# Adding indirect DMAs for the gathers of the second mixture, onto a residual normalised ahead

## The chip, the cores and the metric

The kernel runs on one core of one Trainium2 chip. The metric is the device time of one launch in microseconds, as a median of several runs. TensorE (PE in the profile) multiplies matrices, VectorE (DVE), ScalarE (ACT) and gpsimd (POOL) work on vectors, SyncE (SP) issues plain DMAs, and gpsimd also issues the indirect ones.

## The reference, cut to what matters

The input is 8 batches of 512 tokens of 128 channels. Four stages follow each other, each of the form x + layernorm(stage(layernorm(x))): a memory recurrence, a mixture of experts, a state-space scan, and a second mixture of experts. The last one is the one that the change touches:

```python
xn = layernorm(x) * gamma + beta
probs = softmax(xn @ router_w.T)                  # 8 experts
topk_p, topk_i = top_k(probs, 2)
dense_gate = zeros(N, 8).at[arange(N), topk_i].add(topk_p)
out = 0
for e in range(8):
    gate, up = split((xn * dense_gate[:, e]) @ gate_up_w[e].T)
    out = out + (silu(gate) * up) @ down_w[e].T
stage = x + out                                    # x here: layernorm of the whole's x
result = x_whole + layernorm(stage)
```

So for each token the stage's result is a residual (the normalised input of the stage) plus the outputs of two experts, and a layer norm of that sum is added to the whole's x.

## The kernel before

A token lies on a partition: 4096 tokens are 32 tiles of 128, four tiles (TPB) to a batch. `xres` holds x, `big[0]` to `big[3]` are four arrays of 32 tiles each, and `f_res` is `big[3]` seen as tiles.

**The second mixture** sorts tokens by expert. The tokens are in two shares of four batches (16 tiles) each. For a share DVE finds the two experts of each token and the row that each copy gets in a sorted list (`row_of[:, k, t]`, k is 0 for the first choice and 1 for the second). DVE scales the rows by the first gain into `xe[0]` (`big[0]`), ScalarE by the second gain into `xe[1]` (`big[1]`, L1739). Gpsimd scatters them to `sorted_rows` in DRAM by indirect DMAs, one for each tile and choice (L1081). Behind that the experts run over 40 tiles a share, 80 in all: SyncE loads four tiles at a time, TensorE, ScalarE and DVE make the rows, and SyncE stores four at a time to `made_rows` (L1297). The stores raise the semaphores made0 and made1.

**The gathers** (`gather_gpsimd`, L1089 to L1094) are also indirect DMAs of gpsimd, one for each tile and choice, 64 for the mixture. Those of the first share start when its last row is stored, while the experts work on the second share; those of the second share start behind the last store. A gather brings 128 rows of 512 bytes from `made_rows` over the spent `xe[k]` and raises the semaphore `back{b}` of its batch by 16. The first mixture has its own gathers by the same function, and raised each `back{b}` by 128.

**The end** is a pipeline over batches (`moe1_vector` and `moe1_scalar`, from L1708). ScalarE makes the residual `f_res` of a batch from `xres` by scale and shift for each token (`layer_norm`, L867, four activations) and raises x_normed. DVE waits for that and for the batch's 8 gathers, adds `xe[0]` and `xe[1]` to `f_res` (L1716), and takes statistics and moments (`stats` L156, `moments` L164 to L167). ScalarE takes the root (L1751), DVE the reciprocal and the shift (L1722, L1723), ScalarE normalises `f_res` in place (L867 again), DVE adds it to `xres` (L1729), and SyncE stores the batch to the output. In program order DVE handles statistics of batch s, then the reciprocal of s-1, then the last add of s-2. ScalarE's residual of batch s+1 stands ahead of the root of s; those of batches 0 and 1 stand right behind the experts' loop.

Of the kernel before, what the change touches and what calls it, by code (L numbers as in the profile page):

```python
# [15 lines left out]
ALU = mybir.AluOpType  # L16
# [4 lines left out]
BATCH, SEQ, H = 8, 512, 128  # L21
TOKENS = BATCH * SEQ
TILES = TOKENS // P
TPB = SEQ // P
# [6 lines left out]
SHARE_B = (0, 4, 8)  # L31
SHARE_T = tuple(b * TPB for b in SHARE_B)
SHARE_SLOTS = tuple(2 * n * TPB + EXPERTS for n in SHARES)
SLOTS = sum(SHARE_SLOTS)
SLOT_AT = (0, SHARE_SLOTS[0])
# [50 lines left out]
def build(nc, x_d, packed_d, up0_d, down0_d, up1_d, down1_d, out_d):  # L86
    ctx = ExitStack()
    with ctx:
        def sb(name, shape, dt=F32):
            return ctx.enter_context(nc.sbuf_tensor(name, shape, dt))  # L90

        def sem(name):
            return ctx.enter_context(nc.semaphore(name))


        xres = sb("xres", [P, TILES, H])
# [44 lines left out]
        def sg(name):  # L141
            if name not in S:
                S[name] = sem(name)
            return S[name]
# [4 lines left out]
        def vdo(v, i):  # L149

            i.then_inc(v_step, cv.one())
            v.wait_ge(v_step, cv.now)
# [710 lines left out]
        def layer_norm(dst, src, b, twice=False):  # L863

            by, add = (rstd2, shift2) if twice else (rstd, shift)
            for t in range(b * TPB, (b + 1) * TPB):
                i = nc.scalar.activation(dst[:, t, :], src[:, t, :], ACT.Identity, bias=add[:, t:t + 1],  # L867
                                         scale=by[:, t:t + 1])
            return i
# [15 lines left out]
        rows_d, made_d = [in_dram("sorted_rows")] * 2, [in_dram("made_rows")] * 2  # L885
# [14 lines left out]
        row_of = sb("row_of", [P, 2, TILES], I32)  # L900
# [18 lines left out]
        def turned(n, b):  # L919
            return xt_all[:, b * SEQ:(b + 1) * SEQ] if n == 0 else xb[:, b % 2]  # L920
# [16 lines left out]
        def route_slot_scalar(act, n, s, asked, share):  # L937

            if s < BATCH:
                act.wait_ge(sg("rstd_ready"), asked)  # L940
                layer_norm(rows_of[n], xres, s, twice=(n == 1)).then_inc(sg("xa_ready" if n == 0 else "rows_normed"), 1)
            if 1 <= s <= BATCH:
                b = s - 1
                act.wait_ge(sg("xa_turned"), n * BATCH + b + 1)
                if n == 1 and b >= 2:
                    act.wait_ge(sg("lg_done"), n * BATCH + b - 1)
                nc.scalar.activation(turned(n, b), bank[:, T0 + b % 2, :], ACT.Identity).then_inc(sg("xb_ready"), 1)
                if b == RANK_AT - 1:
                    share(0)
                if b == BATCH - 1:  # L950
                    share(1)
# [137 lines left out]
        def gather_gpsimd(pool, n, dst, flow):  # L1089


            def gather(h, t):
                for k in range(2):
                    nc.gpsimd.indirect_dma_start(  # L1094
                        dst[k][:, t, :], None, made_d[n][h][:, :],
                        bass.IndirectOffsetOnAxis(ap=row_of[:, k, t:t + 1], axis=0)
                    ).then_inc(sg(f"back{t // TPB}"), 16)

            for h in range(2):
                for q in range(2):  # L1100
                    pool.wait_ge(sg(f"made{q}"), 16 * (n * SLOTS + SLOT_AT[h] + SHARE_SLOTS[h]) // 8)
                for t in range(SHARE_T[h], SHARE_T[h + 1]):
                    gather(h, t)
                    done = t + 1 - SHARE_T[1]
                    if done in AHEAD:
                        flow(AHEAD.index(done))
            for s in range(len(AHEAD), BATCH + 1):
                flow(s)
# [80 lines left out]
        def has(s, lag):  # L1189
            return not isinstance(s, int) or 0 <= s - lag < SLOTS  # L1190

        def need(eng, name, value, base=0):


            if not isinstance(value, int) or value > 0:
                eng.wait_ge(sg(name), base + value)
# [49 lines left out]
        def experts_scalar(act, n):  # L1246
            at0 = n * SLOTS

            def slot(s, m, r):
                if has(s, 0):  # L1250
                    need(act, "x_turned", s + 1, at0)
                    need(act, "gu_done", s - 1, at0)
                    nc.scalar.activation(xT2[:, m % 2, :], bank[:, XT + m % 2, 0:P], ACT.Identity).then_inc(sg("xT_in"), 1)  # L1253
                if has(s, 1):
                    o = (m - 1) % 2
                    need(act, "gu_done", s, at0)
                    need(act, "hb_ready", s - 2, at0)
                    nc.scalar.activation(sgb[:, o, :], bank[:, GU + o, 0:MID], ACT.Silu).then_inc(sg("silu_ready"), 1)  # L1258
                if has(s, 2):
                    o = m % 2  # L1260
                    need(act, "h_turned", s - 1, at0)
                    need(act, "y_done", s - 3, at0)
                    nc.scalar.activation(hTb[:, o, :], bank[:, HT + o, 0:MID], ACT.Identity).then_inc(sg("hT_in"), 1)  # L1263

            tiles_on(act, slot)
# [104 lines left out]
        f_res = tiles(big[3])  # L1370
# [301 lines left out]
        xe = [tiles(big[0]), tiles(big[1])]  # L1672
# [32 lines left out]
        def share_batches(h):  # L1705
            return range(SHARE_B[h], SHARE_B[h + 1])

        def moe1_vector(v):  # L1708
            experts_vector(v, 1)
            for s in range(BATCH + 2):  # L1710
                if s < BATCH:
                    four = slice(s * TPB, (s + 1) * TPB)
                    v.wait_ge(sg(f"back{s}"), 2 * 16 * 2 * TPB)
                    v.wait_ge(sg("x_normed"), s + 1)
                    for k in range(2):
                        vdo(v, nc.vector.tensor_tensor(f_res[:, four, :], f_res[:, four, :], xe[k][:, four, :], ALU.add))  # L1716
                    stats(v, f_res, s)
                    last_asked[s] = moments(v, s * TPB, (s + 1) * TPB)
                if 0 <= s - 1 < BATCH:
                    four = slice((s - 1) * TPB, s * TPB)  # L1720
                    v.wait_ge(sg("std_ready"), s)
                    vdo(v, nc.vector.reciprocal(rstd[:, four], var2[:, four]))  # L1722
                    nc.vector.tensor_tensor(shift[:, four], neg_mean[:, four], rstd[:, four], ALU.mult  # L1723
                                            ).then_inc(sg("last_scale"), 1)
                if s >= 2:
                    four = slice((s - 2) * TPB, (s - 1) * TPB)
                    n_normed[0] += 1
                    v.wait_ge(sg("normed"), n_normed[0])
                    nc.vector.tensor_tensor(xres[:, four, :], xres[:, four, :], f_res[:, four, :], ALU.add).then_inc(sg("x_out"), 1)  # L1729

        def moe1_scalar(act):
            def share(h):
                tl, of, _ = share_of(h)
                act.wait_ge(sg("key_ready"), h + 1)
                nc.scalar.activation(of(pr), of(key), ACT.Exp).then_inc(sg("pr_ready"), 1)
                act.wait_ge(sg("rows_ready"), 2 + h + 1)
                for b in share_batches(h):
                    for t in range(b * TPB, (b + 1) * TPB):
                        i = nc.scalar.activation(xe[1][:, t, :], rows1[:, t, :], ACT.Identity, scale=gain[:, 1, t:t + 1])  # L1739
                    i.then_inc(sg("xe1_ready"), 1)  # L1740

            flow_scalar(act, "scan", f_res,
                        lambda s, asked: route_slot_scalar(act, 1, s, asked, share), ROUTE_LAG)
            experts_scalar(act, 1)
            for s in range(-1, BATCH + 1):
                if s + 1 < BATCH:
                    layer_norm(f_res, xres, s + 1).then_inc(sg("x_normed"), 1)
                if 0 <= s < BATCH:
                    four = slice(s * TPB, (s + 1) * TPB)
                    act.wait_ge(sg("var_ready"), last_asked[s])  # L1750
                    nc.scalar.activation(var2[:, four], var[:, four], ACT.Sqrt).then_inc(sg("std_ready"), 1)  # L1751
                if s >= 1:
                    act.wait_ge(sg("last_scale"), s)
                    layer_norm(f_res, f_res, s - 1).then_inc(sg("normed"), 1)
# [4 lines left out]

        def moe1_gpsimd(pool):  # L1760
            scatter_gpsimd(pool, 1, xe, lambda s: flow_gpsimd(s, True))
            gather_gpsimd(pool, 1, xe, lambda s: None)

        def moe1_sync(sync):
            sync.wait_ge(sg("y_out"), SLOTS)
# [142 lines left out]
```

## Time and profile before

| | us |
|---|---|
| median of 3 runs | 1162.76 |
| lowest and highest | 1162.42, 1163.83 |
| the profiled execution | 1161.71 |
| its span | 1159.9 |
| second mixture: from its first scatter to the last store's issue | 909.7 to 1104.65 |
| gathers of the first share | 1039.52 to 1079.2 |
| gathers of the second share | 1107.58 to 1148.3 |

The span is the time between the first and last recorded instruction; the execution's own time has 1.8 us around it. The profile has a page, with the chain of work that ended last by share, and views of the trace: the chain in order of time, a timeline for each engine, the busy time in a stretch, and the durations of one line's instructions. A row of gpsimd's indirect DMA is the time in which gpsimd prepares it; its data lands later, and the time from the issue to the landing is listed apart.

### The profile page before, as it was taken

Reading aid. Unit: us, or ns where it says so; the run is one execution under the profiler, and the core shown is the slowest. Engines: PE = TensorE matmul, PEld = TensorE weight load, DVE = VectorE, ACT = ScalarE, POOL = GpSimd, SP = SyncE. Lnnn points to the kernel's source line nnn. Section 1 sums busy time; section 2 is a strip of 40 time slices with the busy share of each in tenths; the row PEclk is TensorE's granted clock in tenths of the full one; section 3 lists DMA queues with packets and bytes.
Section 4 is the critical chain, followed back from the end, with each engine's and each line's share of the span. In section 5 each row is a group of like instructions: output and inputs, shape, how many; then the busy total and the mean of one; then the engine's idle time right before and its main releaser. Section 6 shows DMA issues by size and latency. Waiting matters only on the chain.

```text
span 1159.9 us, 16028 instructions
## 1 busy us (share of the span) xinstructions
PE 775.0 (67%) x3624; PEld 431.2 (37%) x3625; DVE 744.1 (64%) x2094; ACT 554.4 (48%) x1281; POOL 564.7 (49%) x616
## 2 busy tenths in 40 slices
PE   3664898348959999435638888888844208999900
PEld 2322565145536666312203333333314205666600
DVE  5577887584513333658749999999969652333363
ACT  1241111473225555236766666666646314555572
POOL 3003332350776054387307666666657477317164
PEclk9695555657979999858869999999975558999955
DMA  9200000000124244410000000000000013324322
GB/s 342 90 1 1 1 0 1 0 1 1 51 80 118 82 114 111 149 32 25 3 1 0 1 1 0 0 0 0 0 0 1 19 52 116 96 79 126 85 75 79
DMA packets 69855, 56.03 MB, mean 48 GB/s; under 512 B 5680, under 2 KB 65072, under 8 KB 69168
## 3 DMA queue, kind: packets, MB, share of 16 engines
q1 hardware_dynamic: 61328, 35.18, 10.1%
q0 software_dynamic: 8192, 16.79, 5.3%
q10 hardware_dynamic: 288, 3.54, 0.7%
q8 instruction: 17, 0.28, 0.1%
q14 instruction: 30, 0.25, 0.1%
HBM read 29.27 MB, written 26.21 MB: 48 GB/s over the span
## 4 chain that ended last, share of the span: by engine, by line
PE 36%; POOL 20%; DVE 18%; issue 15%; ACT 6%; DMA 3%; DVEq 0%; POOLq 0%; SPq 0%; ACTq 0%
PE bank L1222 12%; PE bank L1240 6%; POOL big L1094 5%; POOL sorted_rows L1081 5%; DVE scratch L1547 4%; POOL scratch L1620 3%; PE bank L1232 3%; POOL rstd L182 3%; DVE scratch L1573 2%; PE bank L1638 2%; DVE st L156 2%; PE bank L1217 2%; ACT big L867 2%; PE bank L345 1%; PE bank L359 1%
## 5 line engine op out<-in xcount | busy, mean ns | idle before, releaser
L1620 POOL TENSOR_TENSOR scratch<-scratch 128x512 f32<-128x512 f32 x128 | 162.4, 1269 | 112.0 <-DVE scratch L1547 109.3
L1094 POOL DMA_INDIRECT big<-made_rows,row_of x128 | 125.6, 981 | 181.8 <-DMA made_rows<-scratch 140.9
L1276 DVE TENSOR_TENSOR scratch<-scratch,bank 128x256 f32<-128x256 f32 x160 | 67.4, 421 | 207.5 <-ACT scratch L1258 206.5
L1638 PE MATMUL bank<-scratch,pk 128*128 128x512 f32 x256 | 149.6, 668 | 34.7 <-POOL scratch L1620 23.6
L1222 PE MATMUL bank<-experts_up,scratch 128*128 x320 | 168.9, 610 | 0.0
L1081 POOL DMA_INDIRECT sorted_rows<-big,row_of x128 | 123.6, 966 | 80.8 <-issue 37.8
L1547 DVE TENSOR_TENSOR_SCAN scratch<-bank,scratch 128x512 f32<-128x512 f32 x128 | 156.0, 1219 | 0.5
L182 POOL TENSOR_TENSOR rstd<-var,pow_c 128x4 f32<-128x4 f32 (+1 forms) x73 | 83.9, 1149 | 85.1 <-DVE var L167 52.9
L1258 ACT ACTIVATE scratch<-bank 128x256 f32<-128x256 f32 x160 | 61.5, 384 | 97.7 <-PE bank L1222 97.7
L1596 ACT ACTIVATE scratch<-bank 128x512 f32<-128x512 f32 x128 | 76.2, 595 | 63.3 <-POOL scratch L1620 61.4
L1240 PE MATMUL bank<-experts_down,scratch 128*128 x640 | 98.8, 277 | 0.2
L1593 ACT ACTIVATE bank<-big,scratch 128x512 f32 (+1 forms) x128 | 87.9, 686 | 17.6 <-DVE scratch L1547 17.6
L1573 DVE TENSOR_TENSOR scratch<-big,bank 128x512 f32<-128x512 f32 x128 | 85.7, 670 | 5.8 <-PE bank L1653 5.7
L1240 PEld LDWEIGHTS bank<-experts_down,scratch 128*128 128x128 f32 x640 | 84.0, 191 | 1.6 <-issue 0.5
L1232 PEld LDWEIGHTS bank<-pk,scratch 128*128 128x128 f32 x320 | 43.8, 142 | 96.4 <-issue 62.6
L1638 PEld LDWEIGHTS bank<-scratch,pk 128*128 128x128 f32 x256 | 44.1, 203 | 86.1 <-POOL scratch L1620 67.4
L867 ACT ACTIVATE big<-big,shift,rstd 128x128 f32<-128x128 f32 x128 | 52.4, 482 | 44.8 <-POOLq L192 44.4
L1217 PE MATMUL bank<-pk,scratch 128*128 128x128 f32 x160 | 45.2, 283 | 41.4 <-DMA scratch<-sorted_rows 39.1
L1253 ACT ACTIVATE scratch<-bank 128x128 f32<-128x128 f32 x160 | 44.4, 278 | 54.0 <-PE bank L1217 39.0
L971 PE MATMUL bank<-pk,big 128*128 128x128 f32 x64 | 17.8, 433 | 77.6 <-DVE big L1680 41.8
L1232 PE MATMUL bank<-pk,scratch 128*128 128x128 f32 x320 | 62.3, 276 | 6.3 <-issue 5.7
L1263 ACT ACTIVATE scratch<-bank 128x256 f32<-128x256 f32 x160 | 60.6, 379 | 8.0 <-PE bank L1232 7.9
(259 smaller groups left out, 1469.1 us busy)
## 6 DMA issues: line engine op xcount, KB each, us to landing
scratch<-sorted_rows SPq DMA_DIRECT2D x40, 256.0 KB, 2.9
made_rows<-scratch SPq DMA_DIRECT2D x40, 256.0 KB, 2.2
sorted_rows<-zeros SPq DMA_DIRECT2D x2, 2560.0 KB, 24.8
experts_up<-up ACTq DMA_DIRECT2D x1, 2304.0 KB, 10.3
xres<-x SPq DMA_DIRECT2D x4, 512.0 KB, 9.2
sorted_rows<-big,row_of POOLq DMA_INDIRECT x128, 2.2
big<-made_rows,row_of POOLq DMA_INDIRECT x128, 2.6
experts_up<-up SPq DMA_DIRECT2D x1, 2048.0 KB, 9.0
```

Source lines behind the costliest of these rows:

```text
L182: nc.gpsimd.tensor_tensor(rstd[:, lo:hi], var[:, lo:hi], pow_c[:, lo:hi], ALU.pow).then_inc(p_step, cp.one())
L1081: nc.gpsimd.indirect_dma_start(rows_d[n][h][:, :], bass.IndirectOffsetOnAxis(ap=row_of[:, k, t:t + 1], axis=0), src[k][:, t, :], None).the ...
L1094: nc.gpsimd.indirect_dma_start(dst[k][:, t, :], None, made_d[n][h][:, :], bass.IndirectOffsetOnAxis(ap=row_of[:, k, t:t + 1], axis=0)).the ...
L1222: nc.tensor.matmul(bank[:, GU + o, :], xT2[:, o, :], experts_up[:, e, :], start=True, stop=True).then_inc(sg("gu_done"), 1)
L1232: i = nc.tensor.transpose(bank[:, HT + o, c * P:(c + 1) * P], hb[:, o, c * P:(c + 1) * P], ident)
L1240: i = nc.tensor.matmul(bank[:, YB + o, 0:H], hTb[:, o, c * P:(c + 1) * P], experts_down[:, e, c, :], start=(c == 0), stop=(c == 1))
L1547: nc.vector.tensor_tensor_scan(sta[:, p], da[:, p], db[:, s % 4], 0.0, ALU.mult, ALU.add).then_inc(sg("state_ready"), 1)
L1573: nc.vector.tensor_tensor(db[:, s % 4], at_b(dt, b), bank[:, BB + s % 2, :], ALU.mult).then_inc(sg("db_ready"), 1)
L1593: nc.scalar.activation(da[:, s % 2], at_b(dt, b), ACT.Exp, scale=neg_a[:, 1, s:s + 1]).then_inc(sg("da_ready"), 1)
L1596: nc.scalar.activation(cs[:, s % 2], bank[:, CB + s % 2, :], ACT.Identity).then_inc(sg("cs_ready"), 1)
L1620: nc.gpsimd.tensor_tensor(yc[:, s % 4], sta[:, s % 2], cs[:, s % 2], ALU.mult).then_inc(sg("yc_ready"), 1)
L1638: nc.tensor.matmul(bank[:, Y_B, :], ident, yc[:, s % 4], start=(s == 0), stop=(s == STATE - 1)).then_inc(sg("y_summed"), 1)
```

## The change

The gathers of the second mixture don't write over `xe[k]` any more but add to `f_res` in the DMA (`compute_op=ALU.add`). `f_res` must then hold the residual before the first of them, so ScalarE makes it for all eight batches ahead of the experts' loop. DVE's two adds for each batch go, and DVE waits for the 8 DMAs of a batch alone. Two adds to the same bytes must not overlap, so the second choice of a batch waits in gpsimd's program until the first choice has landed (`back{b}` at 16 * 3 * TPB = 192: 128 from the first mixture, and 64 from 4 DMAs), and the gathers are issued in another order, in which the next batch's first choice lies between.

```diff
--- before.py
+++ after.py
@@ -1710,10 +1710,7 @@
             for s in range(BATCH + 2):
                 if s < BATCH:
                     four = slice(s * TPB, (s + 1) * TPB)
-                    v.wait_ge(sg(f"back{s}"), 2 * 16 * 2 * TPB)
-                    v.wait_ge(sg("x_normed"), s + 1)
-                    for k in range(2):
-                        vdo(v, nc.vector.tensor_tensor(f_res[:, four, :], f_res[:, four, :], xe[k][:, four, :], ALU.add))
+                    v.wait_ge(sg(f"back{s}"), 16 * 4 * TPB)
                     stats(v, f_res, s)
                     last_asked[s] = moments(v, s * TPB, (s + 1) * TPB)
                 if 0 <= s - 1 < BATCH:
@@ -1741,10 +1738,10 @@
 
             flow_scalar(act, "scan", f_res,
                         lambda s, asked: route_slot_scalar(act, 1, s, asked, share), ROUTE_LAG)
+            for b in range(BATCH):
+                layer_norm(f_res, xres, b).then_inc(sg("x_normed"), 1)
             experts_scalar(act, 1)
-            for s in range(-1, BATCH + 1):
-                if s + 1 < BATCH:
-                    layer_norm(f_res, xres, s + 1).then_inc(sg("x_normed"), 1)
+            for s in range(BATCH + 1):
                 if 0 <= s < BATCH:
                     four = slice(s * TPB, (s + 1) * TPB)
                     act.wait_ge(sg("var_ready"), last_asked[s])
@@ -1759,7 +1756,29 @@
 
         def moe1_gpsimd(pool):
             scatter_gpsimd(pool, 1, xe, lambda s: flow_gpsimd(s, True))
-            gather_gpsimd(pool, 1, xe, lambda s: None)
+            add_gpsimd(pool)
+
+        def add_gpsimd(pool):
+
+            def add(h, b, k):
+                if k == 0:
+                    pool.wait_ge(sg("x_normed"), b + 1)
+                else:
+                    pool.wait_ge(sg(f"back{b}"), 16 * 3 * TPB)
+                for t in range(b * TPB, (b + 1) * TPB):
+                    nc.gpsimd.indirect_dma_start(
+                        f_res[:, t, :], None, made_d[1][h][:, :],
+                        bass.IndirectOffsetOnAxis(ap=row_of[:, k, t:t + 1], axis=0), compute_op=ALU.add
+                    ).then_inc(sg(f"back{b}"), 16)
+
+            for h in range(2):
+                for q in range(2):
+                    pool.wait_ge(sg(f"made{q}"), 16 * (SLOTS + SLOT_AT[h] + SHARE_SLOTS[h]) // 8)
+                for b in share_batches(h):
+                    add(h, b, 0)
+                    if b > SHARE_B[h]:
+                        add(h, b - 1, 1)
+                add(h, SHARE_B[h + 1] - 1, 1)
 
         def moe1_sync(sync):
             sync.wait_ge(sg("y_out"), SLOTS)
```

How this moves instructions shows at three places. On gpsimd, the gathers at the end of its program; before (made0 and made1 are the stores of the experts' rows, in the brackets is what an instruction waits for):

```order
L1094 DMA big<-made_rows,row_of 128x128 [waits made1,made0]
L1094 DMA big<-made_rows,row_of 128x128 x31
L1094 DMA big<-made_rows,row_of 128x128 [waits made1,made0]
L1094 DMA big<-made_rows,row_of 128x128 x31
L88 UNCONDITIONAL_BRANCH
```

The same place now, for the last share's end:

```order
L1769 DMA big<-made_rows,row_of 128x128 [waits x_normed]
L1769 DMA big<-made_rows,row_of 128x128 x3
L1769 DMA big<-made_rows,row_of 128x128 [waits back6]
L1769 DMA big<-made_rows,row_of 128x128 x3
L1769 DMA big<-made_rows,row_of 128x128 [waits back7]
L1769 DMA big<-made_rows,row_of 128x128 x3
L88 UNCONDITIONAL_BRANCH
```

The count is the same; the 64 are cut into sixteen groups of four, and each group of a second choice waits for a semaphore that gpsimd's own earlier DMAs raise.

On ScalarE, the place between the second share's scaling (now L1736) and the experts' loop (L1253 is its first line):

```order
-L1735 ACTIVATE scratch<-scratch 128x128
-L1739 ACTIVATE big<-big,gain 128x128 x16
+L1732 ACTIVATE scratch<-scratch 128x128
+L1736 ACTIVATE big<-big,gain 128x128 x16
+L867 ACTIVATE big<-xres,shift,rstd 128x128 x32
 L1253 ACTIVATE scratch<-bank 128x128 x2
```

The 32 activations that make the residual are new there, and the groups of four and eight behind the experts' loop are gone.

On DVE, the first batches behind the experts' loop:

```order
-L1716 TENSOR_TENSOR big<-big 128x512 x2
-L156 BN_STATS st<-big 128x6 x4
-L164 BN_AGGR mv<-st 128x2 x4
-L166 TENSOR_SCALAR neg_mean<-mv 128x4
-L167 TENSOR_SCALAR var<-mv 128x4
...
+L156 BN_STATS st<-big 128x6 x4
+L164 BN_AGGR mv<-st 128x2 x4
+L166 TENSOR_SCALAR neg_mean<-mv 128x4
+L167 TENSOR_SCALAR var<-mv 128x4
```

The pair of adds at the head of each batch is gone, eight times; the rest keeps its order.

## Rows read from the trace of the kernel before

**Rows 1.** The page's chain that ended last: shares of the span by engine.

```profile
PE 36%; POOL 20%; DVE 18%; issue 15%; ACT 6%; DMA 3%; DVEq 0%; POOLq 0%; SPq 0%; ACTq 0%
```

**Rows 2.** Chain in order of time, last 55 us: start us, us, engine and line.

```profile
1104.65 2.17 DMA made_rows<-scratch
...
1147.37 2.58 DMA big<-made_rows,row_of
...
1151.42 0.88 DVE st L156 x4
```

**Rows 3.** Timeline of gpsimd: start us, us, engine line op; idle before in brackets.

```profile
1107.58 0.94 POOL L1094 DMA_INDIRECT big<-made_rows,row_of  x1 [28.36 <-DMA made_rows<-scratch]
1108.82 1.40 POOL L1094 DMA_INDIRECT big<-made_rows,row_of  x1 [0.30 <-issue]
...
1120.56 1.05 POOL L1094 DMA_INDIRECT big<-made_rows,row_of  x1 [0.30 <-issue]
...
1130.65 1.17 POOL L1094 DMA_INDIRECT big<-made_rows,row_of  x1 [0.30 <-issue]
...
1140.86 1.22 POOL L1094 DMA_INDIRECT big<-made_rows,row_of  x1 [0.30 <-issue]
1142.38 0.94 POOL L1094 DMA_INDIRECT big<-made_rows,row_of  x1 [0.30 <-issue]
```

**Rows 4.** Busy time by engine in the tail; DMA queues there, last column engines' share.

```profile
1107.50:1150.00 42.50, 0.00 (x0) 0.00 (x0) 22.04 (x96) 20.69 (x56) 31.29 (x32) 0.50 0.31 81
...
q0 software_dynamic: 1024, 2.10, 20.1%
q1 hardware_dynamic: 2640, 1.31, 10.6%
```

**Rows 5.** Timeline of DVE (batches 4 to 7), then line L1716: min/median/max ns.

```profile
1119.37 1.42 DVE L1716 TENSOR_TENSOR big<-big 128x512 f32<-128x512 f32 x2 [0.48 <-DMA big<-made_rows,row_of]
...
1139.84 1.42 DVE L1716 TENSOR_TENSOR big<-big 128x512 f32<-128x512 f32 x2 [6.36 <-DMA big<-made_rows,row_of]
1141.29 0.87 DVE L156 BATCH_NORM_STATS2 st<-big 128x6 f32<-128x128 f32 x4
...
1143.05 0.69 DVE L1729 TENSOR_TENSOR xres<-xres,big 128x512 f32<-128x512 f32 x1
1149.97 1.42 DVE L1716 TENSOR_TENSOR big<-big 128x512 f32<-128x512 f32 x2 [6.24 <-DMA big<-made_rows,row_of]
...
L1716 DVE TENSOR_TENSOR big<-big x16: 683/692/694, 1105.1 to 1150.7; 128x512 f32<-128x512 f32 x16
```

**Rows 6.** Timeline of ScalarE ahead of the experts; line L867 at the end: min/median/max ns.

```profile
911.46 1.63 ACT L867 ACTIVATE big<-big,shift,rstd 128x128 f32<-128x128 f32 x4
913.00 1.64 ACT L867 ACTIVATE big<-xres,shift,rstd 128x128 f32<-128x128 f32 x4
...
939.49 4.78 ACT L1739 ACTIVATE big<-big,gain 128x128 f32<-128x128 f32 x16 [11.95 <-DVE row_of L1053]
962.07 0.28 ACT L1253 ACTIVATE scratch<-bank 128x128 f32<-128x128 f32 x1 [17.80 <-PE bank L1217]
...
L867 ACT ACTIVATE big<-xres,shift,rstd x32: 477/478/483, 1103.3 to 1135.6; 128x128 f32<-128x128 f32 x32
```

**Rows 7.** Lines of gather and scatter: min/median/max ns, then us to landing.

```profile
L1094 POOL DMA_INDIRECT big<-made_rows,row_of x64: 940/944/1404, 1039.5 to 1147.4; - x64
...
DMA to landing us min/median/max: 2.5/2.5/3.4
...
L1081 POOL DMA_INDIRECT sorted_rows<-big,row_of x64: 954/958/1177, 909.7 to 996.6; - x64
...
DMA to landing us min/median/max: 2.2/2.2/3.2
```

**Rows 8.** Busy time without gathers beside the experts, and with them.

```profile
1000.00:1020.00 20.00, 19.11 (x101) 12.24 (x99) 7.05 (x23) 10.50 (x34) 0.00 (x0) 1.00 0.27 79
1040.00:1060.00 20.00, 18.98 (x100) 12.18 (x99) 7.05 (x22) 10.52 (x33) 15.13 (x17) 1.00 0.44 114
```

## The prediction

> **What bounds the kernel now.** I read four views in this order. First the page's chain by engine [rows 1]: over the whole span TensorE carries 36% of it, but gpsimd is second with 20%. A share over the span says nothing of the last stage, so second the chain in order of time there [rows 2]. The last tile of the experts is stored at 1104.65 us; from 1107.58 to 1149.97 the chain is nothing but gathers, one after the other, and after them DVE's two adds (L1716), the statistics and what hangs on them. Third, gpsimd's timeline [rows 3]: a gather is 0.94 us busy and the next starts 1.25 us after it, whatever the data do. 32 of them (the second share: 16 tiles, two experts each) stand between the last store and the end. So this stage is bound by how fast gpsimd issues gathers, not by their bytes: in it DVE is busy 22.04 of 42.50 us, ScalarE 20.69, TensorE not at all, and the DMA engines 31% [rows 4]. Fourth, DVE's rows of the last batch [rows 5]: only what DVE and ScalarE do after the last landing (1149.95) is on the path, about 10 us.
>
> **Part 1, the adds leave DVE.** Sixteen adds of 128x512, 692 ns each in the median [rows 5], go: 11.1 us of DVE. Those of batches 0 to 6 run while gpsimd still issues gathers, and DVE then waits for landings: 0.48 us before batch 4, 6.36 and 6.24 us before batches 6 and 7 [rows 5]. Only batch 7's two are on the path. They start at 1149.97, and the statistics start at 1151.42: **-1.45 us**. What follows them keeps its order on DVE and ScalarE, and so its length.
>
> **Part 2, normalising the residual ahead.** Its 32 ScalarE activations move from the tail to the place between the second share's scaling (L1739) and the experts. Four of them take 1.63 to 1.65 us and the next four start 1.54 us later [rows 6], so the 32 take 8 x 1.55 = 12.4 us, and 32 x 0.478 = 15.3 us if nothing overlapped. At that place ScalarE idles 17.80 us, until 962.07 [rows 6], since the first rows of the experts are still being scattered. Ahead of them nothing waits for ScalarE: the scaling that gpsimd's scatter needs is issued before. So this costs **0**; it would cost the excess if the cover were under 15.3 us. At the tail DVE's waits for batches 4 to 7 ended with landings and not with these 32 [rows 5], so their removal there gives nothing.
>
> **Part 3, the order of the gathers and the new waits.** The count stays 64 and all stay on gpsimd's queue. The order within a share becomes: first choice of a batch (4), first choice of the next (4), second choice of the first (4), and so on. Gpsimd now waits before each second choice until the first choice of the same tiles has landed; everything queued behind that is gathers, and DVE waits for these. The last gather of the first choice is issued 5 issues before the second choice starts, 5 x 1.25 = 6.2 us, and a gather lands 2.5 us after its issue, 3.4 at most [rows 7]. So the waits are over when they are reached: **0**, with 3.7 us to spare. The last batch still ends with the 32nd gather. Batch 6 ends with gather 28 instead of 24, at 1142.38 + 2.5 = 1144.9 (if issues cost what they did), and its own work on DVE without the adds is 1143.74 - 1141.29 = 2.5 us [rows 5], done at 1147.4, ahead of batch 7's landing at 1149.95: hidden, by 2.5 us. The waits on x_normed are met some 80 us before.
>
> **Part 4, the price of a gather that adds.** The trace has no adding DMA, so this term is unknown and is bounded in two pieces. *Issue.* The 32 issues of the second share are on the path one by one; those of the first share are not, as 28.36 us of idle time stand behind them [rows 3]. The number of rows and indices is the same. The nearest rows are the two directions of the indirect DMA: 958 ns for a scatter, 944 for a gather [rows 7]. Whatever the direction changes in the work of a row costs 14 ns, and I take one such step: 32 x 0.014 = **+0.45 us**. The lower bound is 0. The upper: as if each adding gather were prepared like two plain ones, one for the rows to be added and one for the rows that they are added to, +0.944 x 32 = +30.2 us. I take the value near the lower end, since the one change of form that the trace shows, the direction, moved the row by 1.5%. *Landing.* Scatter 2.2, gather 2.5 [rows 7]: I take their difference, **+0.3 us**, once, since only the last landing is on the path; the upper end is a second landing after the first, +2.5. The engines' time is no bound: the plain gathers took 20.1% of the 16 engines in 42.5 us [rows 4], 0.27 us of an engine for each 1.25 us issue, and 10.6% is other traffic, so an adding one would have to cost over four times that to be what sets the pace.
>
> The first share's gathers run beside the experts. TensorE was busy 18.98 us in 20 with plain gathers beside it, and 19.11 without [rows 8]: nothing to lose or win there unless the extra read stretches the loads of the experts' rows, which I price at 0. The granted clock there is 1.00, the full 2.4 GHz, and no TensorE work moves; in the tail TensorE is idle.
>
> Where the adding form is concerned, the Trainium skill speaks against this change. Row first: the plain gather's issue row lasts 944 ns, and no row splits it. "GPSIMD Engine Reference", section "When to use GPSIMD", states that two of the engine's cores write the descriptors, one the reads and the other the writes; "Collectives: The Full Stack", section "The bandwidth ceiling: the fold count and why AG ≠ RS ≠ AR", states that an add in the DMA path needs two source reads and emits two read descriptors where a copy emits one. By both, the core that writes the reads has twice the work, and the issue row could reach twice its length; by my rows it stays. The sum would then be rival A's, of +14.0 to +30.7 us, instead of -0.7.
>
> **The sum**, against the profiled execution (span 1159.9 us, its own time 1161.71, the median of three runs 1162.76, so 1.05 more than the profiled one): -1.45 + 0 + 0 + 0.45 + 0.3 = -0.7 us. The span would be 1159.2, and the median 1162.76 - 0.7 = **1162.1 us**. The adding gathers may give the little back that the adds save: the whole gain that is for sure is 0.12%.
>
> **Rivals.**
> *A. The issue grows, as an add concerns two sets of rows* (slower, the other side of a forecast of no change). Place: each of the 32 issues behind the last store. It decides from (1.45 - 0.3)/32 = 36 ns on 944; from (2.33 + 1.15)/32 = 109 ns the kernel is measurably slower. If half of the issue time is for naming the rows, and doubles: +0.472 x 32 = 15.1, with -1.45 + 0.3: +14.0, 1176.7 us. If all of it: +30.2, and the first share's gathers, now 32 x 1.888 + 31 x 0.30 = 69.7 us from 1039.52, end at 1109.2, after the 1107.58 at which the second share began, +1.6: 1193.5 us. For it: a gather that adds has to reach its destination twice, and the issue row is nearly all of the pace. Against: the two directions of the indirect DMA differ by 14 ns only, so the row seems to hold much that doesn't depend on what is done with each row of the tile.
> *B. The landing is a second round trip*, +2.5 in place of +0.3 and +0.45: 1162.76 - 1.45 + 0.45 + 2.5 = 1164.3. Still no wait in gpsimd's queue, as 5.0 is under 6.2. For it: the destination must be read before it is written. Against: both reads can start together.
> *C. The stretched gathers vanish* (faster). Four of the 32 issues ran 1.40, 1.05, 1.17 and 1.22 us [rows 3], each some 1 us after DVE began a batch, as at 1119.37 and 1139.84 [rows 5]; together 1.06 us over 0.944. If DVE's adds did that, and the adding form costs nothing: -1.45 - 1.06 = -2.5, 1160.3 us. Against: the statistics run at the same moments, and they stay.
> *D. ScalarE's early block isn't hidden*, because the experts' rows come sooner or the activations run longer; 32 x 0.478 = 15.3 under 17.80 speaks against it. At 1 us over: 1163.1, the same within the measurement.
>
> **How the numbers follow.** A measurement of this kernel can tell about 0.2%, 2.33 us: under 1160.4 is faster, over 1165.1 slower. My forecast's case (issue longer by under 109 ns, landing by under 1 us): 45%; B 4%; D 1%; these are "same", 50%. C 5%, and "faster" is no more, as even it barely gets there. A from 109 ns on has 45%: 32% up to 1180, 13% above. The range goes from C's 1160.3 to 1180.0: it leaves out 13% above and 3% below, which is less than 2 in 10, and it can't end lower without cutting A at its half-way price. For the likeliest case alone the range is 1160.3 to 1165.1.
>
> **What would show it.** The gathers' row of the second share: 0.94 to 1.00 us busy and 1.25 to 1.3 apart if I'm right; over 1.05 busy is A. Their landing: 2.8 us, or 5.0 in B. No idle time of gpsimd on its own landings between first and second choices. ScalarE's 32 activations between 944.3 and 956.7, and the first row of the experts on ScalarE still at 962. DVE's statistics of batch 7 right at the last landing, and 8.5 us from the landing to the span's end, where it was 9.95. The prediction is wrong if the pace of the gathers changes by more than 0.1 us, or if a landing exceeds 6.2 us, so that gpsimd waits in its own queue.

## The result and the profile after

| | before | changed |
|---|---|---|
| median, us | 1162.61 (1162.42 to 1163.83, 4 runs) | 1179.46 (1177.83 to 1182.57, 4 runs) |
| the profiled execution, us | 1161.71 | 1177.83 |
| its span, us | 1159.9 | 1176.0 |

The ratio is 1.0146, with a 95% interval from 1.0124 to 1.0168: the changed kernel is slower by 16.9 us (1.5%), and the interval leaves no doubt of the sign. I had forecast no measurable change, 1162.1.

The chain of waits in order of time, of the changed kernel, over the last 77 us (start us, us, what), answers to [rows 2]:

```profile
1098.71 2.19 DMA made_rows<-scratch
1100.90 6.02 issue
1106.91 1.54 POOL big L1769
...
1164.27 3.23 DMA big<-made_rows,row_of
1167.52 0.88 DVE st L156 x4
...
1172.61 0.69 DVE xres L1726
```

The chain follows the wait back to the store before the last, 1098.71, and calls the rest "issue". The line of the stores shows that the last of them goes out at 1104.0:

```profile
L1297 SPq DMA_DIRECT2D made_rows<-scratch x16: 378/391/397, 1001.2 to 1104.0; - x16
```

From 1106.91 on the chain is the gathers (L1769 now), as it was from 1107.58, but the last of them starts at 1164.27 instead of 1147.37. The adds of DVE are gone between landing and statistics.

Line L1769 of the changed kernel (minimum, median, maximum in ns; then who waited; then the time to landing) answers to [rows 7]:

```profile
L1769 POOL DMA_INDIRECT big<-made_rows,row_of x64: 1534/1542/1615, 1039.0 to 1164.3; - x64
...
  DVE st L156: 48.3, 4
...
DMA to landing us min/median/max: 3.2/3.3/4.4
```

Each of the 64 takes 1542 ns where a plain one took 944: +598 ns. Gpsimd's timeline answers to [rows 3]:

```profile
1096.38 1.54 POOL L1769 DMA_INDIRECT big<-made_rows,row_of  x1 [0.30 <-issue]
1106.91 1.54 POOL L1769 DMA_INDIRECT big<-made_rows,row_of  x1 [8.99 <-issue]
1108.76 1.54 POOL L1769 DMA_INDIRECT big<-made_rows,row_of  x1 [0.30 <-issue]
...
1121.69 1.54 POOL L1769 DMA_INDIRECT big<-made_rows,row_of  x1 [0.30 <-issue]
...
1132.77 1.58 POOL L1769 DMA_INDIRECT big<-made_rows,row_of  x1 [0.31 <-issue]
...
1158.71 1.54 POOL L1769 DMA_INDIRECT big<-made_rows,row_of  x1 [0.31 <-issue]
...
1164.27 1.54 POOL L1769 DMA_INDIRECT big<-made_rows,row_of  x1 [0.30 <-issue]
```

Three things stand in it. First, the gathers at 1121.69 and 1158.71 open groups of a second choice (batches 4 and 7), so they wait for an earlier landing, and the gap before them is 0.30 and 0.31 us, as before the others: gpsimd never stood in its own queue. Second, the first share ends at 1097.9 and still has 9.0 us of idle time behind it, of the 28.4 that it had. Third, the pace in the second share is 1.85 us where it was 1.25.

The sum over the two profiled executions closes.

| term | us |
|---|---|
| the second share starts earlier, 1106.91 for 1107.58 | -0.67 |
| first to last issue, 57.36 for 39.79 (31 x 0.598 = 18.54, less about 1.0 of stretched gathers that don't recur) | +17.57 |
| last landing, 3.23 for 2.58 | +0.65 |
| DVE's two adds of batch 7 | -1.45 |
| from the statistics to the end, 8.48 for 8.48 | 0.00 |
| span, 1176.0 - 1159.9 | +16.10 |

Of the first term, 0.39 us was there before the first moved instruction on ScalarE: the second share's scaling starts at 939.10 where it was 939.49.

Busy time in the tail of the changed kernel, and its DMA queues there (from 1107 to 1166), answer to [rows 4]:

```profile
1107.50:1166.00 58.50, 0.00 (x0) 0.00 (x0) 11.25 (x64) 10.52 (x29) 48.85 (x32) 0.50 0.37 57
...
q0 software_dynamic: 4464, 2.03, 28.9%
```

DVE and ScalarE are down to half of what they did, which is what the change takes from them, and apart from the 1.45 us of batch 7 it is worth nothing here: neither set the pace. The queue of the gathers takes 28.9% of the DMA engines' time, so the data path isn't full either. Gpsimd is busy for 48.85 of 58.50 us.

Beside the experts, the same stretch as in the second line of [rows 8]:

```profile
1040.00:1060.00 20.00, 19.06 (x101) 12.23 (x101) 7.05 (x22) 10.57 (x35) 16.64 (x12) 1.00 0.52 102
```

The DMA engines' share is 0.52 where it was 0.44, and TensorE is as busy as before (19.06 and 18.98 us). From the experts' first copy on ScalarE to their last store it is 142.6 us in both kernels. The adding gathers of the first share cost the experts nothing.

### The profile page after: what moved, and what is told of

Its sections match the earlier page's. It is cut to its first block, busy times and chain, and to the rows that moved or that the text cites. A ratio compares the mean times of both kernels' runs of the same rounds, so it can differ in the third digit from the quotient of the medians.

```text
span 1176.0 us, 16004 instructions
## 1 busy us (share of the span) xinstructions
PE 774.8 (66%) x3624; PEld 431.2 (37%) x3625; DVE 732.9 (62%) x2078; ACT 554.5 (47%) x1281; POOL 602.9 (51%) x616
## 4 chain that ended last, share of the span: by engine, by line
PE 35%; POOL 22%; DVE 18%; issue 16%; ACT 6%; DMA 3%; POOLq 0%; DVEq 0%; SPq 0%; ACTq 0%
PE bank L1222 12%; PE bank L1240 6%; POOL sorted_rows L1081 5%; POOL big L1769 4%; DVE scratch L1547 4%; POOL scratch L1620 3%; PE bank L1232 3%; POOL rstd L182 3%; POOL big L1094 3%; DVE scratch L1573 2%; PE bank L1638 2%; DVE st L156 2%; PE bank L1217 2%; ACT big L867 2%; PE bank L345 1%
## 5 line engine op out<-in xcount | busy, mean ns | idle before, releaser
L1769 POOL DMA_INDIRECT big<-made_rows,row_of x64 | 98.9, 1545 | 69.5 <-issue 69.5
L1094 POOL DMA_INDIRECT big<-made_rows,row_of x64 | 64.1, 1002 | 92.2 <-DMA made_rows<-scratch 70.2
L867 ACT ACTIVATE big<-big,shift,rstd 128x128 f32<-128x128 f32 x128 | 52.4, 482 | 44.5 <-POOLq L192 44.1
```

The costliest lines, as they stand in the source:

```text
L1094: nc.gpsimd.indirect_dma_start(dst[k][:, t, :], None, made_d[n][h][:, :], bass.IndirectOffsetOnAxis(ap=row_of[:, k, t:t + 1], axis=0)).the ...
L1769: nc.gpsimd.indirect_dma_start(f_res[:, t, :], None, made_d[1][h][:, :], bass.IndirectOffsetOnAxis(ap=row_of[:, k, t:t + 1], axis=0), comp ...
```

## Experiments

Two theories were open for the 598 ns. F: the adding form makes the issue longer, whatever is around it. O: it is the order, the new waits, or `f_res` as the destination. The kernels of a group ran beside the kernel before on the same chip; the median of that kernel was 1162.27 us in the first group (e1 to e4, 25 runs) and 1163.53 in the second (e5 to e8, 10 runs).

**e1_plain_new_order.** The changed kernel without the add.

```diff
-                        bass.IndirectOffsetOnAxis(ap=row_of[:, k, t:t + 1], axis=0), compute_op=ALU.add
+                        bass.IndirectOffsetOnAxis(ap=row_of[:, k, t:t + 1], axis=0)
```

> The changed kernel with its 64 gathers as plain ones: same order, same waits, same destination, no add in the DMA (so the two experts' outputs aren't summed onto the residual: that part of the computation is left out). Theory F (the adding form alone makes the issue longer): the gathers' rows fall from 1.54 us back to 0.944, 1.25 apart, landing 2.5 instead of 3.3, and the time is that of the kernel before less DVE's two adds of batch 7, 1162.6 - 1.45 = 1161.2 us; if DVE's adds were also what stretched four gathers, 1160.1. Theory O (the order, the new waits or the destination, which other DMAs and ScalarE have just used, make the issue longer): rows stay near 1.54 and the time near 1178 to 1179.

Line L1769 in it:

```profile
L1769 POOL DMA_INDIRECT big<-made_rows,row_of x64: 943/947/987, 1038.3 to 1145.1; - x64
...
DMA to landing us min/median/max: 2.4/2.5/3.6
```

1160.40 us (10 runs), ratio 0.9983 (0.9973 to 0.9994). The issue is back at 947 ns with the same order, waits and destination, so O falls. The longest gather is 987 ns: the long ones of [rows 3] are gone here.

**e2_adds_old_order.** The other way round: the kernel before, with the adding form on the same 64 gathers and nothing else. They add onto the spent rows of `xe`, so the sums are not the reference's.

```diff
-                        bass.IndirectOffsetOnAxis(ap=row_of[:, k, t:t + 1], axis=0)
+                        bass.IndirectOffsetOnAxis(ap=row_of[:, k, t:t + 1], axis=0),
+                        **({"compute_op": ALU.add} if n == 1 else {})
```

> The kernel before, with nothing but the adding form put on the 64 gathers of its second mixture: old order, no new waits, DVE's adds and ScalarE's residual where they were (it adds onto the spent rows of xe, so the sums aren't the reference's). Theory F: rows of 1.54 us, 31 intervals of 1.85 instead of 1.25 (+18.5, less 1.06 if the stretched gathers don't recur), a landing later by 0.7: span 1159.9 + 18.1 to 19.2 = 1178 to 1179, time near 1180.5. Theory O: rows of 0.944 and 1162.6.

```profile
L1094 POOL DMA_INDIRECT big<-made_rows,row_of x64: 1533/1542/2046, 1039.7 to 1166.1; - x64
...
DMA to landing us min/median/max: 3.2/3.2/4.6
```

1181.23 us (2 runs), ratio 1.0156 (1.0136 to 1.0177), and the median issue is again 1542 ns. F stands by an edit in both directions. With DVE's adds back, some gathers are stretched again, up to 2046 ns.

**e3_first_share_adds.** Adding gathers in the first share only. The second has plain ones, into `xe`, with DVE's adds.

```diff
                     v.wait_ge(sg(f"back{s}"), 16 * 4 * TPB)
+                    if s >= SHARE_B[1]:
+                        v.wait_ge(sg("x_normed"), s + 1)
+                        for k in range(2):
+                            vdo(v, nc.vector.tensor_tensor(f_res[:, four, :], f_res[:, four, :], xe[k][:, four, :], ALU.add))
...
+                if h == 1:
+                    for t in range(SHARE_T[1], SHARE_T[2]):
+                        plain(t)
+                    break
```

> The changed kernel for the first share (32 adding gathers beside the experts), the kernel before for the second (32 plain gathers into xe and DVE's adds), with the residual made ahead for all. If only the 32 issues behind the last store are on the path: rows of 1.54 in the first share, ended near 1098 and hidden, rows of 0.944 in the second, and 1162.6 within 1 us. Rival: adding gathers beside the experts slow the loads and stores of the experts' rows; the last store comes later than 1104.65 less the start of the experts, and the time is over 1163.6.

```profile
L1773 POOL DMA_INDIRECT big<-made_rows,row_of x32: 1532/1542/1617, 1041.6 to 1099.0; - x32
...
L1780 POOL DMA_INDIRECT big<-made_rows,row_of x32: 943/947/1043, 1109.8 to 1148.9; - x32
```

1162.83 us (10 runs), ratio 1.0004 (0.9994 to 1.0013): the same as before. 32 gathers that are 598 ns longer, 19 us of gpsimd in all, cost nothing where 28 us of idle time stand behind them. The second share has plain issues of 947 ns and the old pace. So the loss of the changed kernel is that of the 32 behind the last store, as its trace says. The rival was that adding gathers hold up the experts. From their first copy to their last store it is 143.3 us in this trace, 0.8 more than before; the changed kernel has the same gathers there and takes 142.6, so the 0.8 us is not put down to them, and its cause is open.

**e4_ahead_only.** The kernel before, with only the residual made ahead.

```diff
+            for b in range(BATCH):
+                layer_norm(f_res, xres, b).then_inc(sg("x_normed"), 1)
             experts_scalar(act, 1)
-            for s in range(-1, BATCH + 1):
-                if s + 1 < BATCH:
-                    layer_norm(f_res, xres, s + 1).then_inc(sg("x_normed"), 1)
+            for s in range(BATCH + 1):
```

> The kernel before, with only ScalarE's 32 activations for the residual moved ahead of the experts. My prediction's part 2: hidden in ScalarE's idle 17.8 us, the experts start when they did, 1162.6 within 0.5 us. Rival: the block delays the first copies of the experts on ScalarE or the scatter, +1 to +5 us.

ScalarE's timeline in it:

```profile
941.05 4.78 ACT L1739 ACTIVATE big<-big,gain 128x128 f32<-128x128 f32 x16 [11.96 <-DVE row_of L1053]
945.73 12.40 ACT L867 ACTIVATE big<-xres,shift,rstd 128x128 f32<-128x128 f32 x32
963.47 0.28 ACT L1253 ACTIVATE scratch<-bank 128x128 f32<-128x128 f32 x1 [5.34 <-PE bank L1217]
```

1163.57 us (10 runs), 1.3 above the median of its group, ratio 1.0008 (0.9997 to 1.0018). The interval reaches from no difference to 2.1 us, so the times alone don't show a cost of 0; the trace does more. The block takes 12.40 us and 5.34 of the 17.80 us of cover are left. From L1739 to the first copy of the experts it is 22.42 us, where [rows 6] have 962.07 - 939.49 = 22.58. This execution's span is 1.2 us longer, but it was already 1.56 us late at L1739, ahead of the edit. So the trace shows no cost at the place of the block.

**e5_plain_64_rows, e6_adds_64_rows, e7_adds_32_rows.** They price a row in both forms, in the changed kernel; the upper partitions are left out.

```diff
-                        f_res[:, t, :], None, made_d[1][h][:, :],
-                        bass.IndirectOffsetOnAxis(ap=row_of[:, k, t:t + 1], axis=0), compute_op=ALU.add
+                        f_res[0:64, t, :], None, made_d[1][h][:, :],
+                        bass.IndirectOffsetOnAxis(ap=row_of[0:64, k, t:t + 1], axis=0)
```

e6 is this with `compute_op=ALU.add`, e7 the same with 32 for 64.

> The changed kernel with plain gathers of 64 rows each instead of 128 (the upper 64 partitions get nothing and nothing is added: left out). It gives the price of a row in the plain form: at 128 rows the issue row is 944 ns. If the issue is all per row, 472 ns; if it is all fixed, 944; I expect some 700 (half and half).

> The same with adding gathers of 64 rows (upper 64 partitions left out). Theory R (the extra 598 ns are work for each row, 4.7 ns a row): 299 ns above e5_plain_64_rows. Theory S (a fixed cost of another form of instruction): 598 ns above it.

> The same with adding gathers of 32 rows (96 partitions left out). Theory R and a straight line through 128 and 64 rows: the issue row falls by half of what it fell from 128 to 64. Theory S: the part that doesn't fall keeps 598 ns. It also shows the fixed part of the adding form.

Line L1769 of e5:

```profile
L1769 POOL DMA_INDIRECT big<-made_rows,row_of x64: 893/900/1013, 1039.9 to 1145.5; - x64
...
DMA to landing us min/median/max: 2.2/2.4/3.2
```

Of e6:

```profile
L1769 POOL DMA_INDIRECT big<-made_rows,row_of x64: 1404/1413/1537, 1040.3 to 1161.9; - x64
...
DMA to landing us min/median/max: 2.8/2.9/4.1
```

Of e7:

```profile
L1769 POOL DMA_INDIRECT big<-made_rows,row_of x64: 1337/1352/1522, 1040.3 to 1160.1; - x64
```

The last two columns are the packets of the gathers' queue in the second share, divided by its 32 gathers:

| rows in a gather | plain, ns | adding, ns | plain, packets | adding, packets |
|---|---|---|---|---|
| 128 | 947 (e1) | 1542 (changed kernel) | 32 (e1) | 144 (e2) |
| 64 | 900 (e5) | 1413 (e6) | 32 (e5) | 80 (e6) |
| 32 | | 1352 (e7) | | 48 (e7) |

Plain: 47 ns for 64 rows is 0.73 ns a row, and 853 ns are left for none. Adding: 129 ns for 64 rows is 2.02 a row and leaves 1284; from 64 to 32 rows it is 61 ns, 1.91 a row, so two straight pieces agree. What is left for no rows is an estimate, the line drawn on beyond the rows that were run; the plain one rests on two points. Theory R (all of the extra is work for each row) asked for 299 ns between e6 and e5, theory S (all of it is fixed) for 598: it is 513. By these lines the 595 ns between the forms at 128 rows are 431 fixed and 1.28 x 128 = 164 for the rows. The packets show one thing that the form changes: the queue shows one packet for each row of an adding gather and 16 more, and for a plain one 32, whether it has 128 rows or 64. That fits a part of the issue that grows with the rows; it doesn't explain the 431 ns. My guess of some 700 ns for e5 was wrong as well: nine tenths of a plain gather's issue don't depend on its rows. These three had one timed run each (1158.67, 1175.22 and 1173.20 us); only their issue rows and packets are used.

**e8_tail_by_tiles.** A version built on what the trace says of the tail: plain gathers in the old order and the residual ahead (e4), batch 6 finished before the wait for batch 7, and batch 7 added and measured tile by tile, each tile with a semaphore of its own.

```diff
-                    ).then_inc(sg(f"back{t // TPB}"), 16)
+                    ).then_inc(sg(f"late{t % TPB}" if n == 1 and t // TPB == BATCH - 1 else f"back{t // TPB}"), 16)
...
-                if s >= 2:
-                    four = slice((s - 2) * TPB, (s - 1) * TPB)
+                for b in ((BATCH - 3, BATCH - 2) if s == BATCH - 1 else (s - 2,) if s >= 2 and s != BATCH else ()):
+                    four = slice(b * TPB, (b + 1) * TPB)
...
+                if s == BATCH - 1:
+                    for j in range(TPB):
+                        t = s * TPB + j
+                        v.wait_ge(sg(f"late{j}"), 16 * 2)
+                        for k in range(2):
+                            vdo(v, nc.vector.tensor_tensor(f_res[:, t, :], f_res[:, t, :], xe[k][:, t, :], ALU.add))
+                        vdo(v, nc.vector.bn_stats(st[:, t, :], f_res[:, t, :]))
+                    last_asked[s] = moments(v, s * TPB, (s + 1) * TPB)
...
+                if s == BATCH - 1:
+                    act.wait_ge(sg("last_scale"), s)
+                    layer_norm(f_res, f_res, s - 1).then_inc(sg("normed"), 1)
...
```

> A version meant to beat both: plain gathers in the old order, the residual ahead, batch 6 finished on ScalarE and DVE before the wait for batch 7, and batch 7 added and measured tile by tile as its gathers land. After the last landing there remain two adds of 128x128 (0.5 us), one statistics (0.25), the moments, the root, the reciprocal, one normalisation of four tiles (1.6), one add (0.7) and the store, some 7 us where it was 9.95: 1162.6 - 3 = 1159.7 us. Rival: the work after the landing is bound by waits between engines and not by its length, and only DVE's 1.4 us is saved, 1161.2.

Its chain in order of time at the end:

```profile
1147.13 2.75 DMA big<-made_rows,row_of
...
1149.98 0.30 DVE big L1735
...
1150.38 0.30 DVE big L1735
...
1150.70 0.30 DVE st L1736
...
1151.03 0.39 DVE mv L164 x4
...
1152.37 0.49 ACT big L867
...
1154.04 0.69 DVE xres L1729
```

1159.36 us (6 runs) beside 1163.53 for the kernel before, ratio 0.9966 (0.9953 to 0.9979): faster by 0.34%, the fastest of those that compute the whole. From the last landing (1149.88) to the end of its span (1157.4) it is 7.5 us, where it was 9.95. These 2.4 us lie at the low end of what the interval allows (2.4 to 5.5 us); where the rest of the 4.2 us between the medians comes from, if it is real, isn't shown. The gathers' pace, 1.25 us, is untouched, and with it some 40 us of the tail.

## Why the prediction was wrong

**Where it was wrong.** The step that failed is in part 4: the issue of an adding gather, which I took at 944 + 14 ns. It is 1542, and 32 times 0.598 is 19.1 us where I had 0.45. That term alone is larger than the way from my -0.7 us to the +16.1 us between the two spans: +19.1 for the issues, -1.0 for lengthened gathers that don't recur, -0.7 for the earlier start, -1.45 for the adds. I drew the 14 ns from the difference between scatter and gather, and a difference between two plain forms bounds nothing of a third. e5 and e6 show it: by the lines through them about 850 ns of a plain gather are fixed, and the step from a copy to an add changes the fixed part itself, by some 431 ns.

**Rival A was the case by its size, and by a smaller part of its mechanism.** Its half-way price was +0.472 us an issue and 1176.7 us; measured are +0.598 and 1179.46, just inside the range's upper end. I had it and the forecast at 45% each, and named the narrower one. It reached its price by taking half of the issue as the naming of the rows, and doubling that. In the runs the rows are about a tenth of a plain issue (0.73 x 128 = 94 of 947 ns). Their price goes from 0.73 to 2.02 ns a row, beyond twofold, and that makes only 164 of the 595 ns. That the half-way price came near is thus in part luck. The Trainium skill states in "Collectives: The Full Stack", section "The bandwidth ceiling: the fold count and why AG ≠ RS ≠ AR", that an add in the DMA path emits two read descriptors where a copy emits one. The price of a row goes the same way, by a factor of 2.8; the whole issue grows by a factor of 1.63. What the fixed 431 ns are is open; no run here opens the issue up.

**The point from which A decides.** I had put it at 36 ns on 944, and 109 for a measurable loss; 598 is far beyond both. The change could win 1.45 us and had 32 issues to lose it on: that asymmetry stood in the profile, and it should have moved the chances. The worst case of A, 1193.5 us, leaves out the 0.30 us gap behind the first share's last gather; nothing hangs on it.

**The other terms.** The adds on the path: -1.45 predicted; between landing and statistics they are gone, and the rest is 8.48 us on both sides. The early block: 12.4 us predicted, 12.40 measured, no cost in e4's trace. New waits: 0 predicted; every gap within a share is 0.30 to 0.32 us. Batch 6's turn on DVE done before batch 7 lands: it ends at 1162.5, the landing is at 1167.5. The landing: +0.3 predicted, +0.65 measured for the last. Measured from the end of the issue it is 3.3 - 1.54 = 1.8 us against 2.5 - 0.94 = 1.6, so three quarters of the later landing is the longer issue, and rival B's second round trip isn't there. The first share: hidden, as said; 8.99 us were left, and e3 shows that it costs nothing. TensorE beside it: 0 predicted, 19.06 us busy in 20 where it was 18.98.

**Rival C's cause was right, but incomplete, and too small to matter.** It put the long gathers down to DVE's two adds of a batch. The traces let one say more. In all ten traces, every gather of the second share that is lengthened by more than 0.05 us starts while DVE is in one of its adds of two arrays from SBUF, and the closer to the end of that add it starts, the less it is lengthened. In the kernel before, the gather at 1108.82 [rows 3] starts 0.59 us before the end of the pair of adds

```profile
1108.00 1.41 DVE L1716 TENSOR_TENSOR big<-big 128x512 f32<-128x512 f32 x2
```

and takes 0.46 us more than the median. Those at 1120.56, 1130.65 and 1140.86 start 0.23, 0.36 and 0.40 us before such an end and take 0.11, 0.23 and 0.28 more. Each time the excess is what is left of the add, less 0.12 to 0.13 us. (In e4 two gathers start within 0.03 us after the start of an add; they take 0.94 us, and it is the pair of adds that takes 1.47 us for 1.42.) The last add onto `xres` (L1729, now L1726) does it too, and it stays in the changed kernel. In e7, which has no other add of that size in its tail:

```profile
1144.49 0.68 DVE L1726 TENSOR_TENSOR xres<-xres,big 128x512 f32<-128x512 f32 x1
1144.87 1.52 POOL L1769 DMA_INDIRECT big<-made_rows,row_of  x1 [0.30 <-issue]
```

This gather starts 0.30 us before the end and takes 0.17 us more than the 1.35 of the others. So whether a kernel has long gathers is a matter of when they start. With DVE's two adds in, the longest plain one of the second share is 1404 ns in the kernel before and 1375 in e4, but only 1043 in e3, where none starts with more than 0.22 us of an add left. Without them it is 987 in e1. What the two engines share is not shown. From first to last gather of the second share it is 38.83 us in e1 and 39.67 in e4; with the 1.45 us that makes 2.3 us for e1, where 1.9 were measured (0.7 to 3.1 by the interval).

## What to carry to other kernels

Where a stage is paced by the issue of indirect DMAs, their number times the issue time is its length. Moving arithmetic into them is then a loss if it makes the issue longer by more than the work taken off the end of the path, divided by the count: here 1.45 us over 32, 45 ns, against 598. The same adding gathers are free where gpsimd has idle time behind them (e3), so ask for each group of them what stands behind the last one. A form of instruction that the trace doesn't show should be priced with one small run, since two forms that agree with each other say nothing of it; and few large indirect DMAs are better than many small ones, as a plain gather of 128 rows costs only 47 ns more than one of 64.

## What I had not expected of the hardware

A plain gather of 128 rows of 512 bytes has 947 ns of issue, of which only about 0.73 ns are for each row. The adding form costs 595 ns more, about 431 of it for no row at all. Its queue shows one packet for each row and 16 more (144, 80 and 48), where the plain form has 32 packets for 128 rows or 64. A gather that starts while DVE adds two arrays from SBUF lasts longer by what is left of that add, less some 0.12 us: up to 1.40 us for 0.94 in the plain form, and up to 2.05 for 1.54 in the adding one. No gather of the second share was lengthened by more than 0.05 us while DVE took statistics only.
